# The inverse column transform as two products of 64 rows on two row groups, with one GELU for a pair of banks

## The chip, the cores and the metric

The kernel runs on the eight cores of one Trainium2 chip, one program on all, each on its own sixteen images, with nothing sent between cores. The metric is the device time of the slowest core, in microseconds (us).

## What is computed

A Fourier neural operator in four layers, then an attention block and a mixture of experts, of which the change touches nothing. All is in f32.

```python
def _spectral_conv(x, w):
    x_ft = jnp.fft.rfft2(x, norm='ortho')
    out = jnp.einsum('bixy,ioxy->boxy', x_ft[:, :, :M1, :M2], w.astype(x_ft.dtype))
    ...
    return jnp.fft.irfft2(out_ft, s=(H, W), norm='ortho')
...
for sw, cw, cb in (...):                      # four layers
    x1 = _spectral_conv(x, sw)
    x2 = jnp.einsum('bchw,oc->bohw', x, cw) + cb[None, :, None, None]
    x = _gelu(x1 + x2)
x = _gelu(x @ fc1_w + fc1_b)
```

An image is 64 x 64 with 32 channels; 20 x 20 modes are kept. M1 and M2 are 20.

## The kernel before

The x of a core lies in on-chip memory for the whole time: 128 partitions are four image pairs by 32 channels, and the free dimension is two halves ("octets") of 8192 words, each ordered by row h (64), image of the pair i (2) and column w (64). So 512 words are four rows of two images, and 1024 are eight rows.

A layer on TensorE is: the transform over the width (L870) and over the height (L890), the mixing of channels mode by mode (L913), then back: `back_over_h` (L928), which makes Z in 32 steps of 16 matmuls, 16 steps for each octet, and `finish` (L948), which makes x of the next layer. A bank of `finish` holds 512 columns: `channels(n)` (L934) starts it with the product of `cw` and the old x (the 1x1 convolution, 512 moving columns), and four matmuls add the inverse transform over the width. For these the stationary operand is 128 columns of Z (128 rows: the real and imaginary modes of image 0 in the first 64 rows, those of image 1 in the last 64), and the moving one is the table `back_w`, 128 x 128, which is not zero only in two blocks of 64 x 64 on its diagonal. An f32 matmul appears in the profile as two records, each with a load of the stationary operand (PEld).

ScalarE takes each finished bank, applies GELU with the bias `cb` (L1050) and writes it over the old x. `x_ready` counts banks. The banks of `finish` are a ring of five, `OUT_RING`; for the first five of an octet `channels` runs ahead of the loop. VectorE (L1162) and ScalarE (L1048) copy the steps of L928 in turn from a ring of three banks, `Z_RING`, to Z. The order on TensorE's queue is written out by hand: five `channels`, the 16 steps of octet 0 and two of octet 1, `finish(0)`, 14 steps, five `channels`, `finish(1)`. Before the first step of L928 TensorE waits for DMAs that bring the mixed modes (`V`) in place; SyncE and GpSimd (POOL) issue these.

The next layer begins with sums of x (L280, POOL) and transposes (L1086, VectorE), which wait on `x_ready`. Those of the last quarter of x need the last bank. Behind the last layer comes fc1 (L989), whose matmuls have 64 rows and work in pairs on the two halves of the array, into a pair of banks each, with one GELU of 1024 columns for the pair (L1058).

Of the kernel before, what the change touches and what calls it, by code (L numbers as in the profile page):

```python
# [9 lines left out]
ACT = mybir.ActivationFunctionType  # L10
# [58 lines left out]
def build(nc, t, out):  # L69
    with ExitStack() as ctx:  # L70
# [27 lines left out]
        x = take(OCTS * OCT)  # L98
# [86 lines left out]
        def bank(i):  # L185
            return ps[:, i, :]


        Y_RING, F2_RING, S_RING, Z_RING = (2, 3, 6, 7), (4, 5, 1, 7), (0, 2, 3, 6), (2, 3, 1)
        OUT_RING = (4, 5, 6, 7, 0)  # L190
        AHEAD = len(OUT_RING)
        HID_RING, EX_RING, TP_BANKS = (0, 1, 2, 4), (3, 5, 6), ((0, 7), (6, 0), (6, 0))

        WARM_FIRST = 4
        WARM = (3, 1, 11, 3, 1, 4, 1, 1)
        FC1_PAIRS, FC2_BANK = (6, 4, 0), 2

        def fc_block(n):

# [12 lines left out]
        def bank8(i):  # L212
            return ps[:, i, :].rearrange("p (h w) -> p h w", h=8)
# [88 lines left out]
        def z_step(n):  # L302

            qd, k = divmod(n, 8)
            dst = Z[0:VR, :].rearrange("p (h r o) -> p h r o", h=HW, r=J)[:, :, qd % 2::2]
            return dst[:, :, :, 4 * k:4 * k + 4], bank(Z_RING[n % 3])[0:VR, :].rearrange("p (o r h) -> p h r o", o=4, r=2)

        def load_v(eng, l, first, gate):

# [513 lines left out]
        def _(pe):  # L823
# [27 lines left out]
            for l in range(LAYERS):  # L851
# [64 lines left out]
                def back_over_h(qd, steps=range(8)):  # L916

                    for i, count in enumerate((SP_V, 8 - SP_V)):
                        pe.wait_ge(v_loaded[4 * i + qd], 16 * count * (l + 1))
                    for k in steps:  # L920
                        n = 8 * qd + k
                        if n >= 3:

                            pe.wait_ge(z_dve if n % 2 else z_act, l * 16 + (n - 1) // 2)
                        for c in range(4):
                            for part in range(4):
                                c0 = part * 640 + (4 * k + c) * MODES
                                m = mm(bank(Z_RING[n % 3])[32 * part:32 * part + 32, 128 * c:128 * c + 128],  # L928
                                       V[qd][:, c0:c0 + 32], back_h, start=True, stop=True)
                        m.then_inc(z_ps, 1)  # L930

                def channels(n):

                    mm(bank(OUT_RING[n % 5]), cw, x[:, 512 * n:512 * n + 512], start=True, stop=False)  # L934

                def finish(o):

                    pe.wait_ge(z_dve, l * 16 + 8 * (o + 1))
                    pe.wait_ge(z_act, l * 16 + 8 * (o + 1))
                    for k in range(16):  # L940
                        n = 16 * o + k
                        if k >= AHEAD:

                            pe.wait_ge(x_ready, l * 32 + 24 + n - AHEAD + 1)
                            channels(n)
                        for h in range(4):
                            z0 = (4 * k + h) * 128
                            m = mm(bank(OUT_RING[n % 5])[:, 128 * h:128 * h + 128], Z[0:VR, z0:z0 + 128],  # L948
                                   back_w[0:VR, :], start=False, stop=h == 3)
                        m.then_inc(o_ps, 1)  # L950

                pe.wait_ge(layer_w, l * 16 + 16)
                for n in range(AHEAD):
                    if n == 2:

                        pe.wait_ge(s_sb, l * 15 + 15)
                    channels(n)
                back_over_h(0)
                back_over_h(1)

                back_over_h(2, range(2))
                finish(0)
                back_over_h(2, range(2, 8))
                back_over_h(3)
                for n in range(16, 16 + AHEAD):
                    pe.wait_ge(x_ready, l * 32 + 24 + n - AHEAD + 1)
                    channels(n)
                finish(1)

            def fc2(n):  # L970
# [11 lines left out]
            for v in range(2 * G):  # L982

                if v < 3:
                    pe.wait_ge(x_ready, (149, 152, 150)[v])
                else:
                    pe.wait_ge(g_sb, v - 2)
                for half in range(2):
                    ins = mm(bank(FC1_PAIRS[v % 3] + half), fc1_w[own(half)], fc_x(2 * v + half), start=True, stop=True)  # L989
                ins.then_inc(fc1_ps, 1)  # L990
                if v % 2 and v >= 3:
                    for m in range(2 * v - 6, 2 * v - 2):
                        fc2(m)
# [5 lines left out]
        def _(act):  # L999
# [15 lines left out]
            for l in range(LAYERS):  # L1015

                act.wait_ge(consts, 16 * NCONST)
                if l:
                    act.wait_ge(w_spread, l * 13)
                for n in range(32):  # L1020
                    u, k = divmod(n, 8)
                    act.wait_ge(y_ps, l * 32 + n + 1)
                    dst = Y[:, k * 1280:(k + 1) * 1280].rearrange("p (k i w) -> p k i w", i=2, w=8)
                    src = bank(Y_RING[n % 4])[:, 0:320].rearrange("p (k i w) -> p k i w", i=2, w=2)
                    nc.scalar.activation(dst[:, :, :, 2 * u:2 * u + 2], src, ACT.Identity).then_inc(y_sb, 1)  # L1025
                    if l == 0 and n < 8 * OCTS - FC0_FIRST:
                        x0(FC0_FIRST + n)

                act.wait_ge(quads_loaded, 16)
                act.wait_ge(staged[1], l * 16 + 16)  # L1030
                act.wait_ge(f2_ps, l * 12 + 10)
                spread(7, by_act=True)
                for n in range(15):
                    tt, a = divmod(n, 5)
                    if n == 4:
                        act.wait_ge(staged[2], l * 16 + 16)
                        act.wait_ge(mix_ps, l * 15 + 3)
                        spread(12, by_act=True)
                    act.wait_ge(s_sb, l * 15 + n + 1)
                    nc.scalar.mul(s_part(Sn, tt, a), s_part(S, tt, a), -1.0).then_inc(sn_sb, 1)  # L1040
                act.wait_ge(layer_w, l * 16 + 16)
                for n in range(32):
                    if n % 16 == 0:

                        for m in range(n + 1, n + 16, 2):
                            act.wait_ge(z_ps, l * 32 + m + 1)
                            dst, src = z_step(m)
                            nc.scalar.activation(dst, src, ACT.Identity).then_inc(z_act, 1)  # L1048
                    act.wait_ge(o_ps, l * 32 + n + 1)
                    nc.scalar.activation(x[:, 512 * n:512 * n + 512], bank(OUT_RING[n % 5]), ACT.Gelu,  # L1050
                                         bias=cb).then_inc(x_ready, 1)
            for v in range(2 * G):
                act.wait_ge(fc1_ps, v + 1)
                if v >= 4:
# [195 lines left out]
```

## Time and profile before

| | |
|---|---|
| time, median of 3 runs | 765.08 us (764.02 to 768.67) |
| the profiled execution | 767.96 us |
| its span on the slowest core (4) | 766.1 us |
| spans of the other cores | 755.2 to 763.2 us |
| TensorE: matmuls / weight loads busy | 653.6 us (85%) / 504.0 us (66%) |
| ScalarE, POOL, VectorE busy | 301.7 / 279.4 / 268.2 us |
| DMA | 26.99 MB, mean 35 GB/s |

The profile is of one execution, on the slowest core. PE stands for TensorE's matmuls, PEld for its loads of the stationary operand, ACT for ScalarE, DVE for VectorE. In a timeline a row may merge several instructions of one kind: it then has the start of the first, the time to the end of the last, and their count. In a shape such as 64*128 the first number is the rows and the second the columns of the stationary operand; what follows is partitions by columns that are streamed.

### The profile page before, as it was taken

The page shows a single profiled execution, that of the slowest core. Times are in us where ns is not written, and L with a number is a line of the kernel's source. Part 1 is how long each engine was busy: PE and PEld are TensorE (multiplying, and loading weights), DVE is VectorE, ACT ScalarE, POOL GpSimd, SP SyncE. Part 2 cuts the span into 40 slices and gives each one's busy share as a digit, 9 for nine tenths or more (in the row PEclk, how much of TensorE's full clock was granted, in tenths as well). Part 3 has the DMA queues.
Part 4 walks back from the last instruction along what each step waited for, and adds up shares of the span by engine and source line. Part 5 has one row for each costly group of instructions (what it writes and reads, how often), then busy time and mean ns, then how long its engine had stood idle before and what let it go on. Part 6 is the DMA issues. An engine that isn't in the chain of part 4 may idle for free.

```text
span 766.1 us, 21993 instructions; the slowest of 8 cores (755.2 to 766.1 us)
## 1 busy us (share of the span) xinstructions
PE 653.6 (85%) x10189; PEld 504.0 (66%) x10189; DVE 268.2 (35%) x431; ACT 301.7 (39%) x526; POOL 279.4 (36%) x193
## 2 busy tenths in 40 slices
PE   4567885999979499999885999989499999998995
PEld 1236865888779287878865887779297774323563
DVE  3488451113166120315451113257020200028556
ACT  1355231433462124336331443562134346774342
POOL 2388190046394502645580056384400000014001
PEclk7688997999999889999997999999899999999888
DMA  3300126000001530000126000001520110000000
GB/s 92 123 1 3 40 54 170 6 2 3 1 3 58 111 99 1 4 1 3 40 49 164 18 2 3 1 15 46 118 58 0 33 73 1 1 0 1 0 1 14
DMA packets 11168, 26.99 MB, mean 35 GB/s; under 512 B 3076, under 2 KB 4612, under 8 KB 10916
## 3 DMA queue, kind: packets, MB, share of 16 engines
q1 hardware_dynamic: 7940, 20.65, 9.4%
q0 software_dynamic: 3136, 4.93, 3.4%
q8 instruction: 80, 1.31, 0.7%
q14 instruction: 12, 0.10, 0.0%
HBM read 12.20 MB, written 0.26 MB: 16 GB/s over the span
## 4 chain that ended last, share of the span: by engine, by line
PE 67%; DVE 9%; DMA 8%; POOL 7%; issue 4%; SPq 4%; ACT 0%; DVEq 0%; POOLq 0%
PE ps L928 16%; PE ps L948 15%; PE ps L934 12%; PE ps L890 7%; DMA modes<-modes 5%; POOL modes L280 5%; PE ps L989 4%; PE ps L870 4%; DMA arena<-x 3%; SPq L320 2%; PE ps L975 2%; PE ps L913 2%; DVE arena L1086 2%; DVE modes L280 2%; PE ps L379 1%
## 5 line engine op out<-in xcount | busy, mean ns | idle before, releaser
L280 POOL TENSOR_TENSOR modes<-arena 128x1024 f32<-128x1024 f32 x56 | 133.6, 2422 | 202.8 <-ACT arena L1050 166.1
L948 PEld LDWEIGHTS ps<-arena 128*128 128x128 f32 x1024 | 129.1, 192 | 44.8 <-issue 44.8
L1050 ACT ACTIVATE arena<-ps,arena 128x512 f32<-128x512 f32 x128 | 88.0, 687 | 126.8 <-PE ps L948 126.8
L948 PE MATMUL ps<-arena 128*128 128x128 f32 x1024 | 130.2, 275 | 0.0
L934 PE MATMUL ps<-arena 128*128 128x512 f32 x256 | 128.3, 604 | 0.0
L1162 DVE COPY arena<-ps 128x512 f32<-128x512 f32 x64 | 44.2, 691 | 234.7 <-PE ps L928 131.3
L1086 DVE STREAM_TRANSPOSE arena<-modes 128x1024 f32<-128x1024 f32 x64 | 75.1, 1219 | 85.2 <-ACT arena L1050 73.7
L870 PE MATMUL ps<-arena 128*64 128x80 f32 x2048 | 82.2, 246 | 26.1 <-DVE arena L1086 26.1
L928 PE MATMUL ps<-arena,modes 128*32 128x128 f32 x2048 | 68.2, 301 | 39.4 <-DMA modes<-modes 37.6
L870 PEld LDWEIGHTS ps<-arena 128*64 128x64 f32 x2048 | 79.8, 149 | 29.9 <-DVE arena L1086 21.2
L928 PEld LDWEIGHTS ps<-arena,modes 128*32 128x32 f32 x2048 | 64.4, 123 | 45.5 <-DMA modes<-modes 40.9
L1048 ACT ACTIVATE arena<-ps 128x512 f32<-128x512 f32 x64 | 38.2, 597 | 139.9 <-PE ps L928 139.9
L1025 ACT ACTIVATE modes<-ps 128x320 f32<-128x320 f32 x128 | 61.7, 483 | 44.7 <-PE ps L870 37.4
L928 PE MATMUL ps<-arena 128*32 128x128 f32 x2048 | 58.0, 273 | 1.1 <-issue 1.1
L928 PEld LDWEIGHTS ps<-arena 128*32 128x32 f32 x2048 | 55.9, 110 | 2.0 <-issue 1.4
L890 PE MATMUL ps<-arena,modes 128*64 128x80 f32 x1280 | 53.8, 233 | 0.0
L934 PEld LDWEIGHTS ps<-arena 128*128 128x128 f32 x256 | 41.8, 194 | 17.6 <-issue 17.2
L890 PEld LDWEIGHTS ps<-arena,modes 128*64 128x64 f32 x1280 | 53.4, 137 | 0.0
L530 POOL TENSOR_TENSOR parts<-arena 128x512 fp32r<-128x512 f32 x2 | 2.5, 1261 | 139.0 <-DVE modes L1169 139.0
L295 POOL TENSOR_TENSOR modes<-arena 128x1024 f32<-128x1024 f32 x16 | 29.8, 1895 | 51.6 <-PE ps L890 51.6
L295 POOL TENSOR_TENSOR arena<-arena 128x1024 f32<-128x1024 f32 x20 | 40.4, 2059 | 0.0
L1058 ACT ACTIVATE arena<-ps,arena 128x1024 f32<-128x1024 f32 x32 | 33.8, 1112 | 11.2 <-PE ps L989 11.2
(145 smaller groups left out, 578.5 us busy)
## 6 DMA issues: line engine op xcount, KB each, us to landing
arena<-sw SPq DMA_DIRECT2D x8, 640.0 KB, 4.3
modes<-modes SPq DMA_DIRECT2D x40, 100.0 KB
arena<-modes SPq DMA_DIRECT2D x40, 100.0 KB
arena<-x SPq DMA_DIRECT2D x5, 512.0 KB
modes<-modes POOLq DMA_DIRECT2D x24, 100.0 KB, 5.3
arena<-modes POOLq DMA_DIRECT2D x24, 100.0 KB, 6.4
arena<-tail_w SPq DMA_DIRECT2D x1, 1804.5 KB, 7.8
modes<-sw SPq DMA_DIRECT2D x4, 320.0 KB, 3.9
```

What stands on the lines that cost most here:

```text
L280: ops.tensor_tensor(halves[e % 6].rearrange("p (h w) -> p h w", w=32), src[:, 0], src[:, 1], ALU.subtract if odd else ALU.add).then_inc(do ...
L295: nc.gpsimd.tensor_tensor(dst, src.to_broadcast([128, 8, Q, CH]), own.to_broadcast([128, 8, Q, CH]), ALU.mult).then_inc(w_spread, 1)
L870: m = mm(o[p:p + 64, :, odd], T[u % 2][:, c0 + p // 64:c0 + 128:2], over_w[:, 80 * odd:80 * odd + 80], start=True, stop=True)
L890: m = mm(bank(F2_RING[n % 4])[p:p + 64, 2 * KR * c:2 * KR * c + 2 * KR], Y[:, c0:c0 + 64], over_h[:, 2 * KR * ri:2 * KR * ri + 2 * KR], st ...
L928: m = mm(bank(Z_RING[n % 3])[32 * part:32 * part + 32, 128 * c:128 * c + 128], V[qd][:, c0:c0 + 32], back_h, start=True, stop=True)
L934: mm(bank(OUT_RING[n % 5]), cw, x[:, 512 * n:512 * n + 512], start=True, stop=False)
L948: m = mm(bank(OUT_RING[n % 5])[:, 128 * h:128 * h + 128], Z[0:VR, z0:z0 + 128], back_w[0:VR, :], start=False, stop=h == 3)
L1025: nc.scalar.activation(dst[:, :, :, 2 * u:2 * u + 2], src, ACT.Identity).then_inc(y_sb, 1)
L1048: nc.scalar.activation(dst, src, ACT.Identity).then_inc(z_act, 1)
L1050: nc.scalar.activation(x[:, 512 * n:512 * n + 512], bank(OUT_RING[n % 5]), ACT.Gelu, bias=cb).then_inc(x_ready, 1)
L1086: nc.vector.transpose(dst, src).then_inc(t_sb, 1)
L1162: nc.vector.tensor_copy(dst, src).then_inc(z_dve, 1)
```

## The change

`finish` works on pairs of banks, (4, 5) and (6, 7), of 1024 columns, eight rows of x of both images. Bank i of the pair holds image i, so `channels` reads x with a stride, twice for each pair. For each of the eight rows there are two matmuls: rows 0 to 63 of Z with the first block of `back_w` into the first bank, rows 64 to 127 with the second block into the second. They have 64 rows, 128 columns and 64 moving columns, and the zeros of `back_w` are no longer multiplied. One GELU takes both banks, counts 2, and puts the images back in turn in its destination. For two pairs, not five banks, `channels` runs ahead; for octet 1 the first is issued before the last 12 steps of L928 and the second behind them. `Z_RING` gets a fourth bank, and four steps of octet 1, not two, run ahead of `finish(0)`. The first pairs of fc1 change places to fit.

```diff
-        Y_RING, F2_RING, S_RING, Z_RING = (2, 3, 6, 7), (4, 5, 1, 7), (0, 2, 3, 6), (2, 3, 1)
-        OUT_RING = (4, 5, 6, 7, 0)
-        AHEAD = len(OUT_RING)
+        Y_RING, F2_RING, S_RING, Z_RING = (2, 3, 6, 7), (4, 5, 1, 7), (0, 2, 3, 6), (2, 3, 1, 0)
+        OUT_PAIRS = (4, 6)
...
-                        if n >= 3:
-
-                            pe.wait_ge(z_dve if n % 2 else z_act, l * 16 + (n - 1) // 2)
+                        if n >= 4:
+
+                            pe.wait_ge(z_act if n % 2 else z_dve, l * 16 + n // 2 - 1)
...
                 def channels(n):
 
-                    mm(bank(OUT_RING[n % 5]), cw, x[:, 512 * n:512 * n + 512], start=True, stop=False)
+                    for i in range(2):
+                        mm(bank8(OUT_PAIRS[n % 2] + i), cw, xcols(n, i), start=True, stop=False)
...
-                    for k in range(16):
-                        n = 16 * o + k
-                        if k >= AHEAD:
-
-                            pe.wait_ge(x_ready, l * 32 + 24 + n - AHEAD + 1)
+                    for k in range(8):
+                        n = 8 * o + k
+                        if k >= 2:
+
+                            pe.wait_ge(x_ready, l * 32 + 24 + 2 * n - 2)
                             channels(n)
-                        for h in range(4):
-                            z0 = (4 * k + h) * 128
-                            m = mm(bank(OUT_RING[n % 5])[:, 128 * h:128 * h + 128], Z[0:VR, z0:z0 + 128],
-                                   back_w[0:VR, :], start=False, stop=h == 3)
-                        m.then_inc(o_ps, 1)
+                        for h in range(8):
+                            z0 = (8 * k + h) * 128
+                            for i in range(2):
+                                q = slice(64 * i, 64 * i + 64)
+                                m = mm(bank(OUT_PAIRS[n % 2] + i)[:, 64 * h:64 * h + 64], Z[q, z0:z0 + 128],
+                                       back_w[q, q], start=False, stop=h == 7)
+                        m.then_inc(o_ps, 2)
 
                 pe.wait_ge(layer_w, l * 16 + 16)
-                for n in range(AHEAD):
-                    if n == 2:
-
-                        pe.wait_ge(s_sb, l * 15 + 15)
-                    channels(n)
+                channels(0)
+                pe.wait_ge(s_sb, l * 15 + 15)
+                channels(1)
                 back_over_h(0)
                 back_over_h(1)
 
-                back_over_h(2, range(2))
+                back_over_h(2, range(4))
                 finish(0)
-                back_over_h(2, range(2, 8))
+                pe.wait_ge(x_ready, l * 32 + 24 + 14)
+                channels(8)
+                back_over_h(2, range(4, 8))
                 back_over_h(3)
-                for n in range(16, 16 + AHEAD):
-                    pe.wait_ge(x_ready, l * 32 + 24 + n - AHEAD + 1)
-                    channels(n)
+                pe.wait_ge(x_ready, l * 32 + 24 + 16)
+                channels(9)
                 finish(1)
...
-                    act.wait_ge(o_ps, l * 32 + n + 1)
-                    nc.scalar.activation(x[:, 512 * n:512 * n + 512], bank(OUT_RING[n % 5]), ACT.Gelu,
-                                         bias=cb).then_inc(x_ready, 1)
+                    act.wait_ge(o_ps, l * 32 + 2 * n + 2)
+                    b = OUT_PAIRS[n % 2]
+                    dst = x[:, 1024 * n:1024 * n + 1024].rearrange("p (h i w) -> p h i w", i=2, w=HW)
+                    src = ps[:, b:b + 2, :].rearrange("p i (h w) -> p h i w", w=HW)
+                    nc.scalar.activation(dst, src, ACT.Gelu, bias=cb).then_inc(x_ready, 2)
```

## Rows read from the trace of the kernel before

**Rows 1.** The page, part 1: busy us (share of the span) xinstructions
```profile
PE 653.6 (85%) x10189; PEld 504.0 (66%) x10189; DVE 268.2 (35%) x431; ACT 301.7 (39%) x526; POOL 279.4 (36%) x193
```

**Rows 2.** The page, part 4: shares of the span in the last chain
```profile
PE ps L928 16%; PE ps L948 15%; PE ps L934 12%; PE ps L890 7%; DMA modes<-modes 5%; POOL modes L280 5%; PE ps L989 4%; PE ps L870 4%; DMA arena<-x 3%; SPq L320 2%; PE ps L975 2%; PE ps L913 2%; DVE arena L1086 2%; DVE modes L280 2%; PE ps L379 1%
```

**Rows 3.** The chain in order of time, layer 0: start us, us, what
```profile
142.95 4.66 PE ps L948 x40
...
148.47 0.89 PE ps L948 x8
150.22 0.89 PE ps L948 x8
...
166.88 12.37 PE ps L928 x448
179.24 4.49 PE ps L934 x10
```

**Rows 4.** Windows on `finish`, first and last of eight: busy us (xcount), clock, DMA
```profile
142.90:166.80 23.90, 23.90 (x151) 18.53 (x150) 0.00 (x0) 10.55 (x16) 4.67 (x2) 1.00 0.01 1
...
614.20:638.00 23.80, 23.80 (x153) 18.42 (x151) 0.00 (x0) 10.31 (x15) 0.00 (x0) 1.00 0.09 35
```

**Rows 5.** Timeline, end of layer 0: start, us, what, [idle before <-releaser]
```profile
207.39 4.65 PE L870 MATMUL ps<-arena 128*64 128x80 f32 x128
207.50 0.69 ACT L1050 ACTIVATE arena<-ps,arena 128x512 f32<-128x512 f32 x1 [1.06 <-PE ps L948]
208.22 4.62 DVE L1086 STREAM_TRANSPOSE arena<-modes 128x1024 f32<-128x1024 f32 x4 [24.56 <-ACT arena L1050]
```

**Rows 6.** Timeline: loads of L948, and L934 with its loads
```profile
142.88 4.54 PEld L948 LDWEIGHTS ps<-arena 128*128 128x128 f32 x40 [0.20 <-issue]
...
179.17 4.56 PE L934 MATMUL ps<-arena 128*128 128x512 f32 x10
...
179.71 0.19 PEld L934 LDWEIGHTS ps<-arena 128*128 128x128 f32 x1 [0.24 <-issue]
180.14 0.19 PEld L934 LDWEIGHTS ps<-arena 128*128 128x128 f32 x1 [0.24 <-issue]
```

**Rows 7.** Timeline, tail: matmuls with 64 (L419) and 8 (L433) moving columns
```profile
722.63 1.76 PEld L419 LDWEIGHTS ps<-arena 128*128 128x128 f32 x15
...
736.84 3.98 PE L433 MATMUL ps<-arena 128*128 128x8 f32 x31
```

**Rows 8.** Timeline: from L948 to fc1 (L989), and a later part of fc1
```profile
636.95 1.05 PE L948 MATMUL ps<-arena 128*128 128x128 f32 x8
637.93 0.30 PEld L989 LDWEIGHTS ps<-arena,modes 64*128 64x128 f32 x4
...
642.56 0.30 PEld L989 LDWEIGHTS ps<-arena,modes 64*128 64x128 f32 x4 [0.84 <-ACT arena L1058]
...
642.56 1.99 PE L989 MATMUL ps<-arena,modes 64*128 64x512 f32 x8
```

**Rows 9.** Timeline: loads of L913, from 128 to 64 rows
```profile
104.87 0.29 PEld L913 LDWEIGHTS ps<-arena 64*32 64x32 f32 x16 [0.20 <-issue]
```

**Rows 10.** Timeline of PE around the wait for V, layer 0
```profile
108.09 6.25 PE L934 MATMUL ps<-arena 128*128 128x512 f32 x10
122.96 2.36 PE L928 MATMUL ps<-arena,modes 128*32 128x128 f32 x40 [8.61 <-DMA modes<-modes]
```

**Rows 11.** Groups by line and shape, xcount | busy us, mean ns | idle before
```profile
L948 PE MATMUL ps<-arena 128*128 128x128 f32 x1024 | 130.2, 275 | 0.0
...
L1050 ACT ACTIVATE arena<-ps,arena 128x512 f32<-128x512 f32 x128 | 88.0, 687 | 126.8 <-PE ps L948 126.8
...
L1058 ACT ACTIVATE arena<-ps,arena 128x1024 f32<-128x1024 f32 x32 | 33.8, 1112 | 11.2 <-PE ps L989 11.2
...
L1009 ACT ACTIVATE arena<-ps,arena 128x512 f32<-128x512 f32 x28 | 17.8, 689 | 14.8 <-DVE arena L1097 7.9 <-PE ps L847 6.9
```

**Rows 12.** Windows on L419 and L433, with the granted clock
```profile
722.90:726.40 3.50, 3.50 (x34) 3.50 (x33) 0.47 (x1) 2.08 (x3) 0.00 (x0) 1.00 0.00 0
...
737.00:740.80 3.80, 3.80 (x32) 3.80 (x32) 1.61 (x3) 1.35 (x2) 0.00 (x0) 0.88 0.02 4
```

More of the change, by code:

```diff
@@ L195, in build @@
         WARM = (3, 1, 11, 3, 1, 4, 1, 1)
-        FC1_PAIRS, FC2_BANK = (6, 4, 0), 2
+        FC1_PAIRS, FC2_BANK = (0, 4, 6), 2
         def fc_block(n):
@@ L305, in z_step @@
             dst = Z[0:VR, :].rearrange("p (h r o) -> p h r o", h=HW, r=J)[:, :, qd % 2::2]
-            return dst[:, :, :, 4 * k:4 * k + 4], bank(Z_RING[n % 3])[0:VR, :].rearrange("p (o r h) -> p h r o", o=4, r=2)
+            return dst[:, :, :, 4 * k:4 * k + 4], bank(Z_RING[n % 4])[0:VR, :].rearrange("p (o r h) -> p h r o", o=4, r=2)
         def load_v(eng, l, first, gate):
@@ L927, in back_over_h @@
                                 c0 = part * 640 + (4 * k + c) * MODES
-                                m = mm(bank(Z_RING[n % 3])[32 * part:32 * part + 32, 128 * c:128 * c + 128],
+                                m = mm(bank(Z_RING[n % 4])[32 * part:32 * part + 32, 128 * c:128 * c + 128],
                                        V[qd][:, c0:c0 + 32], back_h, start=True, stop=True)
@@ L984, in _ @@
                 if v < 3:
-                    pe.wait_ge(x_ready, (149, 152, 150)[v])
+                    pe.wait_ge(x_ready, (148, 150, 152)[v])
                 else:
@@ L1041, in _ @@
                 act.wait_ge(layer_w, l * 16 + 16)
-                for n in range(32):
-                    if n % 16 == 0:
-                        for m in range(n + 1, n + 16, 2):
+                for n in range(16):
+                    if n % 8 == 0:
+                        for m in range(2 * n + 1, 2 * n + 16, 2):
                             act.wait_ge(z_ps, l * 32 + m + 1)
```

## The prediction

> **What bounds the kernel now.** I read the page first. TensorE is the busiest engine by far [rows 1], and in the chain that ended last the two largest shares belong to L928 (the transform back over the height) and L948 (the one back over the width, which is changed), and L934 (the channel product) is third [rows 2]. So work added to or taken from these three lines moves the end, unless something else is late next.
>
> The chain in order of time shows one layer as a cycle. TensorE waits for the DMAs of V, runs 18 steps of L928, then the first 16 banks of L948 and L934, then 14 more steps of L928, five channel products, and the other 16 banks [rows 3]. In such a stretch (142.95 to 166.88, then again from 179.24 + 4.49 = 183.73 to about 207.4 us) every bank comes 1.75 us after the one before it (148.47, 150.22). The windows on all eight such stretches (two in each of four layers) show TensorE busy without a gap at granted clock 1.00, that is at 2.4 GHz, and ScalarE busy for 10.3 of 23.8 us [rows 4]. So ScalarE does not set the pace there: one GELU for a pair can't gain anything inside the stretch.
>
> After the last GELU of a layer comes VectorE's transpose of the next layer and then POOL's half sums [rows 5]; the length of that last GELU is on the path, once a layer.
>
> **What a bank costs now.** The timeline of a stretch gives three numbers [rows 6]. (a) 40 loads of 128 columns take 4.54 us and each shows 0.19: (4.54 - 0.19) / 39 = 0.1115 us from one to the next. A matmul on f32 shows as two records, each with its own load, so 128 moving columns cost 0.223 us. (b) The channel product's records of 512 columns follow each other by 0.429 us (4.56 us for 10, the last of which shows some 0.6 to its end; the loads are at 179.71 and 180.14), so one bank costs 0.857. (c) A bank is 8 x 0.1115 + 2 x 0.429 = 1.75 us, which is the step in the chain; two banks are 3.50.
>
> **The change, part by part.** *The products.* Two banks took 16 records with 128 moving columns; now they take 32 with 64 rows and 64 moving columns, in 16 pairs, one for each row group. The streaming of a pair is half of what a record took. But every record still loads 128 columns of Z as its stationary operand, and the loads must be priced too. Three rows price them. In the tail, L419 is a row of 128-column loads with 64 moving columns: 15 loads in 1.76 us, so (1.76 - 0.19) / 14 = 0.112 us each [rows 7]. That is the price of 128 moving columns, although half of them are streamed: the load sets it. L433, with 8 moving columns, is no cheaper (31 records in 3.98 us) [rows 7]. In fc1 (L989), whose operands have the shape in question (64 rows on 128 columns, two row groups), four loads take 0.30 us in all: one after the other it would be 3 x 0.11 + 0.19 = 0.52, in twos it is 0.11 + 0.19. Eight records of 512 columns take 1.99 us, where one after the other it would be 7 x 0.429 + 0.59 = 3.59: loads and products of the two groups run side by side [rows 8]. And the second load of a group still comes 0.11 us after its first, so 64 rows load no faster than 128. So a pair should cost one load, 0.1115 us, and 16 pairs 1.78 us: exactly what the 16 records of two banks take now. The gain in streaming is lost to the loads. The bounds: 0.056 us a pair if the streaming set the pace (half of 0.1115), 0.223 if the loads of the two groups went one after the other. I take 0.1115 since both L419 and L989 point to it.
>
> The Trainium skill, "TensorE: Matmul & The Clock Gate", section LDWEIGHTS, speaks against the change: a load takes its column count over 1.2 GHz and the rows don't matter. An estimate by it is 0.107 us a pair, 16 pairs 1.71 us against the 1.78 of the rows, the same verdict.
>
> *The switches.* Now all of a stretch has one shape, 128 rows by 128 columns. After the change the channel product keeps it and the products have 64 rows. What a change of shape costs is in the passage from L948 to L989: the last L948 record, 0.275 us long, starts at 636.95 + 1.05 - 0.275 = 637.73 us, and the first load of L989 at 637.93, 0.20 later instead of at once [rows 8, 11]. The record streams for 0.11 of that, and for 0.09 the array runs empty; then the load (0.11) is bare as well. When only the number of rows changes (L913, 128 to 64 rows at 32 columns) the load has the same 0.20 us of idle before it [rows 9], so the row count alone is enough. A switch behind a channel product thus costs 0.09 + 0.11 = 0.20 us. One behind a pair costs 0.05 streaming + 0.09 + 0.11 = 0.25 where the next step would have come after 0.11, so 0.14. Together 0.34 for each pair of banks with its channel products in between: 3.50 becomes 3.84 us. There are 6 of these in each stretch (the first two pairs have their channel products done ahead), 8 stretches, 48 in all: 48 x 0.34 = 16.3 us. Below it is nothing, if there is no emptying between these two shapes.
>
> *Between the stretches.* Channels(8) now stands between the first stretch and L928, and channels(9) between L928 and the second. The first adds 0.14 and the second 0.20 over the switches that are there today: 4 x 0.34 = 1.4 us. Against that, the last products pass to fc1 in one shape, 0.2 less, once.
>
> *Channel products ahead.* Today five banks are done before the DMAs of V land (10 records from 108.09 us on, then 8.6 us of idle) [rows 10], now four. The fifth comes behind the wait: 4 x 0.857 = 3.4 us. In the second stretch it moves, but stays on the path, and costs nothing. If the wait for V weren't there it would be the same work, and cost nothing in the first either.
>
> *GELU of a pair.* 32 of 128x1024 in fc1 take 1.112 us, one bank 0.687; a strided destination costs nothing (0.689 in L1009) [rows 11]. In a stretch it must fit into the 3.84 us until the pair's banks are wanted again; it does. For the first two pairs there is only the other pair's 1.78 us, and 1.11 with some 0.2 of latency still fits. At the end of a layer it adds 1.112 - 0.687 = 0.42: 4 x 0.42 = 1.7 us, hidden by nothing, since VectorE's transposes wait for it (idle 24.56 us until L1050) [rows 5].
>
> *The ring of four, and four steps of L928 ahead.* Costed at nothing. The 14 steps of L928 in the second part run at 12.37 / 448 = 0.0276 us a record without a gap [rows 3], so the ring of three held nothing up there; the added steps ahead are taken from behind. Behind finish(0), ScalarE has the longer GELU before its first copy of the new half, but channels(8), 1.7 us, covers that.
>
> The sum: 16.3 + 1.4 - 0.2 + 3.4 + 1.7 = 22.6 us. The profiled execution took 767.96 us with a span of 766.1, so its span becomes 788.7 and its time 790.5; against the median of the runs, 765.08, that is 787.7 us, +3%.
>
> **The rivals.** *The streaming sets the pace* (faster): a pair costs 0.056 us, 64 x 16 x 0.0555 = 56.8 us less, 22.6 - 56.8: 731 us. It decides from the price of a pair: below 0.1115 - 22.6 / 1024 = 0.089 us the kernel gains. For it speaks L870, where two column groups reach 0.036 us a record with loads of 64 columns (128 in 4.65 us) [rows 5]; against it L419. 0.07. The Trainium skill, "TensorEngine Tiling (Array Packing)", section Theoretical Speedup, would have up to twice the speed where the contraction is 64 or less; that is this case.
>
> *No emptying between the two shapes*: 16.3 and 1.4 go, 765.1 + 4.9 = 770 us, within 1%. Against it the 0.20 us in L989 and in L913. 0.08.
>
> *The two groups' loads one after the other*: 0.223 a pair, 1024 x 0.1115 = 114 us more, 902 us. Against it the four loads in 0.30 us. 0.04; a part of it (pairs at 0.13, say, as each start of a pair lies a little after its partner's) would be up to 19 us, 807 us: 0.07.
>
> *The granted clock falls*, as the array now streams for about half of the time within a pair's products. L419 does that for 3.7 us at clock 1.00; L433, with almost no streaming, ends at a mean of 0.88 [rows 12]. If it fell for the first two pairs of each stretch, 3.6 us each at half speed, that were 8 x 3.6 = 29 us more, 817 us. 0.08.
>
> My forecast, loads setting the pace and emptied switches, has 0.66, and by itself it reaches from 780 (half of the switches hidden) to 797 (a pair at 0.12).
>
> **How the numbers follow.** More or less than 1% is about what a measurement of this kernel can tell from no change: 757.4 and 772.7 us. Faster: 0.07. Within 1%: the unemptied switches, 0.08. Slower: the rest, 0.85. The range leaves out the streaming rival, the serial loads, some of the clock's and of the unemptied case: 772 to 806 us.
>
> **What would show it.** In the profile after, L948 should have 2048 loads and records of 64 by 128, starting two by two, and each pair 0.11 us after the last; 0.06 or 0.22 would prove a rival. Between the last product of a pair of banks and the first load of L934 there should be idle time of about 0.09 us beyond the streaming, and again behind the channel products; the chain should show steps of 3.84 us. The stretches should last some 26.5 us instead of 23.8, at clock 1.00. L1050 should have 64 instructions near 1.11 us, and the last one before VectorE's transpose should be followed as closely as now. The forecast fails if the loads of 64 rows are quicker in a row than the few of L989 show, or if the pairs don't form.

## The result

The changed kernel takes 789.89 us (median of 4 runs, 788.26 to 793.07) against 764.55 us before (4 runs, 761.60 to 768.67): a ratio of 1.0313, 95% interval 1.0255 to 1.0371. It is slower by 25.3 us if the medians are subtracted, by 23.9 if one goes by the ratio; 787.7 had been forecast, in a range of 772 to 806. The spans of the eight cores are 779.8 to 786.4 us, where they were 755.2 to 766.1. In some executions the cores of one die had a lower granted clock and took some per cent longer, whatever the kernel; the medians and ratios in this document are of the others alone.

The page of the profile after, parts 1 and 4, which answer to [rows 1, 2]:

```profile
PE 671.1 (85%) x11213; PEld 502.6 (64%) x11213; DVE 266.3 (34%) x431; ACT 283.4 (36%) x462; POOL 279.6 (36%) x193
...
PE ps L927 16%; PE ps L950 15%; PE ps L934 14%; PE ps L889 6%; POOL modes L279 5%; DMA modes<-modes 5%; PE ps L990 4%; PE ps L869 3%; DMA arena<-x 3%; SPq L319 2%; DVE arena L1089 2%; PE ps L976 2%; PE ps L912 2%; DVE modes L279 2%; PE ps L392 1%
```

There are 1024 more matmul records on TensorE and 64 fewer instructions on ScalarE, whose busy time falls from 301.7 to 283.4 us. The products (now L950) keep their 15% of the chain though they stream half as many columns. The channel product (L934) grows from 12 to 14%, with the same number of records as before.

The chain in order of time, layer 0 of the profile after (compare [rows 3]):

```profile
146.92 1.93 PE ps L950 x32
148.85 1.91 PE ps L934 x4
150.76 1.93 PE ps L950 x32
152.70 1.91 PE ps L934 x4
```

A pair of banks now takes 1.93 + 1.91 = 3.84 us instead of 3.50. The timeline of the same stretch shows where it goes:

```profile
147.84 0.86 PEld L950 LDWEIGHTS ps<-arena 64*128 64x128 f32 x14
148.78 0.30 PEld L934 LDWEIGHTS ps<-arena 128*128 128x128 f32 x2
148.78 1.98 PE L934 MATMUL ps<-arena 128*128 128x512 f32 x4
148.96 1.11 ACT L1054 ACTIVATE arena<-ps,arena 128x1024 f32<-128x1024 f32 x1 [3.07 <-PE ps L950]
149.31 0.19 PEld L934 LDWEIGHTS ps<-arena 128*128 128x128 f32 x1 [0.24 <-issue]
149.74 0.19 PEld L934 LDWEIGHTS ps<-arena 128*128 128x128 f32 x1 [0.24 <-issue]
150.69 1.86 PEld L950 LDWEIGHTS ps<-arena 64*128 64x128 f32 x32 [0.76 <-issue]
150.69 2.00 PE L950 MATMUL ps<-arena 64*128 64x64 f32 x32
```

The 32 loads take 1.86 us in all. They start two by two, the second 0.007 us after the first, so (1.86 - 0.19) / 15 = 0.111 us lies between one pair and the next: the price of one load of 128 columns [rows 6, 7], with the loads of the two row groups side by side. Around the channel products the loads are late: the fourth load of L934 starts at 149.74, its matmul 0.43 later at 150.17, and the next load of L950 only at 150.69, 0.52 after that: 0.43 of streaming and 0.09 with nothing in flight. While L934 kept the shape of its neighbours, this load lay under the streaming.

The windows on the two stretches of layer 0, the first of which holds a wait that is new, then the rows of that wait and of the end of the layer:

```profile
140.38:169.90 29.52, 28.75 (x285) 19.57 (x284) 1.29 (x2) 10.68 (x11) 5.11 (x3) 1.00 0.01 2
182.40:209.40 27.00, 27.00 (x285) 19.05 (x286) 2.63 (x3) 7.79 (x7) 9.44 (x5) 1.00 0.00 1
```

```profile
142.47 1.28 ACT L1054 ACT_TABLE_LOAD   x1 [5.38 <-PE ps L950]
143.77 2.12 ACT L1054 ACTIVATE arena<-ps,arena 128x1024 f32<-128x1024 f32 x2
144.93 0.30 PEld L934 LDWEIGHTS ps<-arena 128*128 128x128 f32 x2 [0.90 <-ACT arena L1054]
...
209.43 1.12 ACT L1054 ACTIVATE arena<-ps,arena 128x1024 f32<-128x1024 f32 x1 [2.73 <-PE ps L950]
...
210.57 4.62 DVE L1089 STREAM_TRANSPOSE arena<-modes 128x1024 f32<-128x1024 f32 x4 [25.55 <-ACT arena L1054]
```

The clock stays at 1.00. In layer 0 alone, ScalarE loads a table (1.28 us) between the end of the first pair and its GELU, and TensorE waits some 0.8 us for that pair's banks. At the end of the layer VectorE starts 1.14 us after the last GELU does, where it was 0.72 [rows 5].

### The profile page after: what moved, and what is told of

Read it like the earlier page. It is cut to its first block, busy times and chain, and to the rows that moved or that the text cites. A ratio compares the mean times of both kernels' runs of the same rounds, so it can differ in the third digit from the quotient of the medians.

```text
span 786.4 us, 24041 instructions; the slowest of 8 cores (779.8 to 786.4 us)
## 1 busy us (share of the span) xinstructions
PE 671.1 (85%) x11213; PEld 502.6 (64%) x11213; DVE 266.3 (34%) x431; ACT 283.4 (36%) x462; POOL 279.6 (36%) x193
## 4 chain that ended last, share of the span: by engine, by line
PE 67%; DVE 10%; DMA 8%; POOL 7%; SPq 4%; issue 4%; ACT 1%; DVEq 0%; POOLq 0%; ACTq 0%
PE ps L927 16%; PE ps L950 15%; PE ps L934 14%; PE ps L889 6%; POOL modes L279 5%; DMA modes<-modes 5%; PE ps L990 4%; PE ps L869 3%; DMA arena<-x 3%; SPq L319 2%; DVE arena L1089 2%; PE ps L976 2%; PE ps L912 2%; DVE modes L279 2%; PE ps L392 1%
## 5 line engine op out<-in xcount | busy, mean ns | idle before, releaser
L279 POOL TENSOR_TENSOR modes<-arena 128x1024 f32<-128x1024 f32 x56 | 135.9, 2458 | 222.5 <-ACT arena L1054 182.9
L950 PEld LDWEIGHTS ps<-arena 64*128 64x128 f32 x2048 | 118.7, 188 | 40.2 <-issue 40.2
L1054 ACT ACTIVATE arena<-ps,arena 128x1024 f32<-128x1024 f32 x64 | 71.2, 1114 | 164.7 <-PE ps L950 164.7
L934 PE MATMUL ps<-arena 128*128 128x512 f32 x256 | 129.3, 631 | 0.8 <-ACT arena L1054 0.8
L950 PE MATMUL ps<-arena 64*128 64x64 f32 x2048 | 126.4, 275 | 0.0
L869 PE MATMUL ps<-arena 128*64 128x80 f32 x2048 | 83.8, 248 | 23.5 <-DVE arena L1089 23.5
L934 PEld LDWEIGHTS ps<-arena 128*128 128x128 f32 x256 | 44.9, 194 | 40.2 <-issue 35.5
L294 POOL TENSOR_TENSOR modes<-arena 128x1024 f32<-128x1024 f32 x16 | 29.8, 1892 | 50.8 <-PE ps L889 50.8
L1141 DVE COPY arena<-ps 128x320 f32<-128x320 f32 (+1 forms) x48 | 22.4, 479 | 46.9 <-PE ps L889 46.9
```

The lines of the kernel that those rows point to most:

```text
L279: ops.tensor_tensor(halves[e % 6].rearrange("p (h w) -> p h w", w=32), src[:, 0], src[:, 1], ALU.subtract if odd else ALU.add).then_inc(do ...
L294: nc.gpsimd.tensor_tensor(dst, src.to_broadcast([128, 8, Q, CH]), own.to_broadcast([128, 8, Q, CH]), ALU.mult).then_inc(w_spread, 1)
L869: m = mm(o[p:p + 64, :, odd], T[u % 2][:, c0 + p // 64:c0 + 128:2], over_w[:, 80 * odd:80 * odd + 80], start=True, stop=True)
L934: mm(bank8(OUT_PAIRS[n % 2] + i), cw, xcols(n, i), start=True, stop=False)
L950: m = mm(bank(OUT_PAIRS[n % 2] + i)[:, 64 * h:64 * h + 64], Z[q, z0:z0 + 128], back_w[q, q], start=False, stop=h == 7)
L1054: nc.scalar.activation(dst, src, ACT.Gelu, bias=cb).then_inc(x_ready, 2)
```

## The experiments

Beside the times, the trace gives a finer measure: the length of a stretch of products, from the start of its first to the start of its last record. The stretches hardly differ between cores. The table has the median of the eight cores in layer 1; "L928 ahead" goes from the first step of L928 to the first product, is the mean over the layers, and scatters by 2 us and more between cores. The times of the first two rows are those of the section before. Each ratio below compares with runs of the kernel before that were taken beside the experiment: their median is 767.5 us for the kernels with full rows, four ahead and the first two in quarters, 765.5 for the one with three ahead, and 766.3 (a single run) for the three kernels that leave work out.

| kernel | L928 ahead | first stretch | between | second stretch | time, us |
|---|---|---|---|---|---|
| before | 18.99 | 23.73 | 16.96 | 23.62 | 764.6 |
| changed | 20.83 | 26.59 | 14.65 | 26.59 | 789.9 |
| full rows | 20.82 | 24.58 | 14.36 | 24.48 | 773.3 |
| four ahead | 18.64 | 24.58 | 16.11 | 24.48 | 770.7 |
| quarters, full channels | 21.22 | 21.33 | 14.59 | 20.34 | 744.7 |
| quarters | 18.33 | 17.78 | 15.72 | 18.56 | 723.8 |
| quarters, three ahead | 19.79 | 16.79 | 15.69 | 18.56 | 722.8 |

**The row groups undone (full rows).** Pairs of banks, the GELU of a pair, the order and the rings stay as in the changed kernel; the products are again 128 by 128. With them a bank holds four rows of both images again, so `channels` reads x and the GELU writes it without a stride (not shown).

```diff
-                            for i in range(2):
-                                q = slice(64 * i, 64 * i + 64)
-                                m = mm(bank(OUT_PAIRS[n % 2] + i)[:, 64 * h:64 * h + 64], Z[q, z0:z0 + 128],
-                                       back_w[q, q], start=False, stop=h == 7)
+                            i, c = h // 4, 128 * (h % 4)
+                            m = mm(bank(OUT_PAIRS[n % 2] + i)[:, c:c + 128], Z[0:VR, z0:z0 + 128],
+                                   back_w[0:VR, :], start=False, stop=h % 4 == 3)
```

> The changed kernel with the row groups undone: pairs of banks, one GELU for a pair, the order of the steps, the ring of four and the two pairs of channel products ahead are kept, but a bank is again four rows of both images and its products have 128 rows and 128 moving columns. Theory (row groups and the switches they bring are most of the loss): 764.6 + 3.4 for the fifth channel product, + 1.7 for the longer last GELU, + 0.8 for the first GELU behind its table load = 770.5 us. Rival (pairs, ring and order are what costs): about 790 us.

Measured: 773.29 us, ratio to before 1.0104 (1.0055 to 1.0154), against 770.5 expected: 5.8 us over the median of the runs beside it and 8.7 over 764.6, where 5.9 had been expected. So 16.6 of the 25 us go with the row groups. The number of loads in a row is the same in both kernels (16 steps for a pair of banks), so their difference is the switches: 26.59 - 24.48 = 2.11 us in a second stretch with six of them, 0.35 each.

```profile
147.83 1.78 PE ps L949 x16
149.62 1.72 PE ps L934 x4
151.34 1.78 PE ps L949 x16
```

In the chain (layer 0, the columns as above) the products have 1.78 and the channel products 1.72 us, 0.15 and 0.19 less than in the changed kernel.

The stride went too, and could have been a part of the gain. It wasn't:

```profile
149.89 0.19 PEld L934 LDWEIGHTS ps<-arena 128*128 128x128 f32 x1 [0.24 <-issue]
150.32 0.19 PEld L934 LDWEIGHTS ps<-arena 128*128 128x128 f32 x1 [0.24 <-issue]
```

The channel products follow each other by 0.43 us without the stride, as they do with it (149.31 and 149.74 above), and the GELU of a pair takes 1.11 us in both kernels.

**Four channel products ahead.** The kernel before, with one output bank less (the indices modulo 5 become modulo 4); the order of the pairs of fc1 is that of the changed kernel.

```diff
-        OUT_RING = (4, 5, 6, 7, 0)
+        OUT_RING = (4, 5, 6, 7)
```

> The kernel before with a ring of four output banks instead of five, so that four channel products, not five, are done while the DMAs of V are awaited. Theory: the first stretch of each layer grows by one channel product, 0.857 us, 3.4 us in all: 768.0 us, and the second stretch keeps its length together with the five channel products ahead of it. Rival (the wait for V grows shorter or the product is hidden elsewhere): 764.6 us.

Measured: 770.73 us (8 runs), ratio 1.0047 (1.0010 to 1.0084), so by the ratio 3.6 us more than the kernel before, where 3.4 had been expected, and by the stretches 24.58 - 23.73 = 0.85 us in each layer. The second stretch grows by as much as the part between the stretches loses (0.86 and 0.85). The loss is that of one channel product that is no longer done while the DMAs of V are awaited.

**32 columns are streamed instead of 64.**

```diff
-                                m = mm(bank(OUT_PAIRS[n % 2] + i)[:, 64 * h:64 * h + 64], Z[q, z0:z0 + 128],
-                                       back_w[q, q], start=False, stop=h == 7)
+                                m = mm(bank(OUT_PAIRS[n % 2] + i)[:, 64 * h:64 * h + 32], Z[q, z0:z0 + 128],
+                                       back_w[q, 64 * i:64 * i + 32], start=False, stop=h == 7)
```

> The changed kernel with 32 instead of 64 moving columns in every product of finish; the transform back over the width is left out for half of the columns. The loads stay at 128 columns. Theory (the load sets the pace): the same step of 0.1115 us for a pair, pairs of banks 3.82 to 3.84 us apart, 789 us. Rival (streaming, or streaming and load in a row, sets it): 0.027 us less for each of 1024 steps, 762 us.

Measured: 809.28 and 842.88 us, where the theory had 789 and the rival 762; the total went against both. The step didn't change. The same 32 loads at full clock, and at half clock:

```profile
159.88 1.86 PEld L950 LDWEIGHTS ps<-arena 64*128 64x128 f32 x32 [0.76 <-issue]
...
144.64 3.50 PEld L950 LDWEIGHTS ps<-arena 64*128 64x128 f32 x32 [1.50 <-issue]
```

The first line is as in the changed kernel to the digit, and the stretches without a fall of the clock have 26.40 us against 26.59 (the last pair ahead of each of six switches streams 0.03 us less). So the streaming doesn't set the pace. The second line is the same work in the same profile 15 us earlier, at half the clock:

```profile
144.00:150.00 6.00, 6.00 (x35) 4.33 (x35) 0.00 (x0) 1.11 (x1) 0.00 (x0) 0.50 0.01 3
152.00:168.00 16.00, 16.00 (x154) 10.89 (x154) 0.00 (x0) 4.46 (x4) 4.66 (x2) 0.98 0.01 1
182.00:209.00 27.00, 27.00 (x181) 17.92 (x178) 4.44 (x4) 5.14 (x6) 11.22 (x6) 0.62 0.00 1
```

The third window is the second stretch of the layer: TensorE never idles in it, and the clock still has a mean of 0.62. With half the streaming, the granted clock falls to 0.50 (1.2 GHz) in parts of the stretches, at other places on each core, and this is what the total shows. The prediction had such a fall as a rival, for 64 columns. With 64 columns no stretch of the changed kernel, on any core, is longer than 26.6 us (27.4 with the table load), so it didn't happen there.

**64 columns are loaded instead of 128.** The channel product is written as two of 64 columns side by side.

```diff
-                                m = mm(bank(OUT_PAIRS[n % 2] + i)[:, 64 * h:64 * h + 64], Z[q, z0:z0 + 128],
+                                m = mm(bank(OUT_PAIRS[n % 2] + i)[0:64, 64 * h:64 * h + 64], Z[q, z0:z0 + 64],
```

> The changed kernel with 64 instead of 128 columns of Z as stationary operand, 64 moving columns as before; the transform back over the width is left out for the upper 64 partitions, and the channel product is written as two of 64 columns side by side, with the same streaming. Theory: a pair costs 0.058 us instead of 0.1115, 54.8 us less, of which 3.6 are given back where a pair waits for the GELU of the pair before: 739 us. Rival (a price per record or per row group, not per column loaded): 790 us.

Measured: 742.47 us (one run), against 739 expected.

```profile
149.71 1.01 PEld L951 LDWEIGHTS ps<-arena 64*64 64x64 f32 x32 [0.81 <-issue]
```

The same 32 loads in 1.01 us, (1.01 - 0.14) / 15 = 0.058 a pair, where a load shows some 0.14. Halving the streaming left the step alone, halving the load halved it. So with 64 columns streamed and 128 loaded, the load is what a pair costs.

**Both products on one row group.**

```diff
-                                q = slice(64 * i, 64 * i + 64)
+                                q = slice(0, 64)
```

> The changed kernel with both products of a pair on rows 0 to 63, so on one row group; the second image gets the transform of the first. Count and shape of the instructions stay. Theory (the loads of two row groups run side by side): now they come one after the other, 0.1115 us more for each of 1024 steps, 114 us: 904 us. Rival (they did not run side by side in the changed kernel either): no change, 790 us.

Measured: 1097.69 and 1098.08 us, 308 more than the changed kernel and far over the 114 expected. The timeline, and the windows on the same stretches:

```profile
146.07 2.87 PEld L950 LDWEIGHTS ps<-arena 64*128 64x128 f32 x25
...
159.68 4.60 PEld L950 LDWEIGHTS ps<-arena 64*128 64x128 f32 x21
```

```profile
146.20:148.80 2.60, 2.60 (x25) 2.60 (x25) 0.00 (x0) 0.00 (x0) 0.00 (x0) 1.00 0.00 0
...
160.00:164.00 4.00, 4.00 (x20) 4.00 (x21) 0.00 (x0) 0.00 (x0) 0.00 (x0) 0.50 0.01 4
```

At full clock a load now costs (2.87 - 0.19) / 24 = 0.112 us, so a pair 0.223: one group's loads come one after the other, and the row groups of the changed kernel had them side by side. At half clock a load shows 0.33, and the step is (4.60 - 0.33) / 20 = 0.2135. TensorE was busy throughout, but with products on rows 0 to 63 alone, and the clock, still 1.00 in the first of these windows, has a mean of 0.52 from 150 to 160 us:

```profile
150.00:160.00 10.00, 10.00 (x37) 7.34 (x36) 0.00 (x0) 3.11 (x3) 0.00 (x0) 0.52 0.00 0
```

The expectation had the mechanism, which accounts for 114 us, and left out that the clock would follow: the mean granted clock of the cores is 0.75 to 0.77, where it was 0.92 to 0.94 in the changed kernel, and the other 194 us come with it.

**Quarters, with the channel products in full shape.** If the load of 128 columns is the price, it can be cut: Z's 128 columns as two column groups of 64, beside the two row groups.

```diff
-                                m = mm(bank(OUT_PAIRS[n % 2] + i)[:, 64 * h:64 * h + 64], Z[q, z0:z0 + 128],
-                                       back_w[q, q], start=False, stop=h == 7)
+                                for j in range(2):
+                                    p = 64 * j
+                                    m = mm(bank(OUT_PAIRS[n % 2] + i)[p:p + 64, 64 * h:64 * h + 64],
+                                           Z[q, z0 + p:z0 + p + 64], back_w[q, q], start=False, stop=h == 7)
```

> As the changed kernel, but the products are cut into four of 64 rows by 64 columns; the channel product keeps its 128 by 128 shape, so the shapes still alternate. Theory: 54.8 us less for the products, but the first two pairs of a stretch are now closer together (0.93 us) than a GELU of 1.11 us with 0.2 us of latency, which gives some 0.45 us back eight times: 789.9 - 54.8 + 3.6 = 739 us. The switches stay, 0.34 us for each pair of banks. Rival (the price is that of a record, not of a load's columns): 790 us or more.

Measured: 744.65 us (3 runs, 742.91 to 748.17), ratio 0.9730 (0.9674 to 0.9786), against 739 expected.

```profile
151.52 1.02 PEld L952 LDWEIGHTS ps<-arena 64*64 64x64 f32 x64 [0.76 <-issue]
```

64 loads in 1.02 us: four go side by side, 0.059 us for each four. All of the reference is computed. A pair of banks takes 3.01 us (148.51 to 151.52 for its loads), 0.83 less than in the changed kernel, where 0.86 was expected. Of the 6 us that are missing, the first stretches have about 4: they are 1 us longer than the second ones (21.33 against 20.34). The chain shows it, on layer 0 of this kernel, and a row of the second stretch shows what would have been:

```profile
142.89 1.55 PE ps L952 x94
144.44 1.50 issue
```

```profile
179.08 1.96 PEld L952 LDWEIGHTS ps<-arena 64*64 64x64 f32 x128 [0.76 <-issue]
```

Behind 94 records in 1.55 us TensorE stands still for 1.50 us, and waits for nothing that the profile shows. The products of two pairs lie in one piece here. So do they in the second stretch, and there 128 loads run through in 1.96 us. The traces of the eight cores have such a stop, of 0.5 to 1.8 us, in 31 of the 32 first stretches and in none of the second. What differs is what comes ahead: 20 steps of L928 in the first, a channel product in the second.

**Quarters throughout.** The channel product too is cut, into its two blocks of 64 by 64 that aren't zero, so that the shape never changes in a stretch. Two row groups then write the same bank in turn, and the kernel puts a semaphore between the channel product and the products of a bank; a third pair of banks and channel products two pairs ahead are meant to keep TensorE from waiting for it. The fourth bank of the ring of L928 is kept, but two steps of octet 1 run ahead of `finish(0)` again, not four.

```diff
-        OUT_PAIRS = (4, 6)
+        OUT_PAIRS = (4, 6, 0)
+
+        def out_pair(n):
+            return OUT_PAIRS[n % 8 % 3]
...
-                        mm(bank8(OUT_PAIRS[n % 2] + i), cw, xcols(n, i), start=True, stop=False)
+                        for j in range(2):
+                            p = slice(64 * j, 64 * j + 64)
+                            m = mm(bank8(out_pair(n) + i)[p], cw[p, p], xcols(n, i)[p], start=True, stop=False)
+                    m.then_inc(c_ps, 1)
...
-                        if k >= 2:
-
-                            pe.wait_ge(x_ready, l * 32 + 24 + 2 * n - 2)
-                            channels(n)
+                        pe.wait_ge(c_ps, l * 16 + n + 1)
...
                         m.then_inc(o_ps, 2)
+                        if k < 6:
+                            if k >= 1:
+                                pe.wait_ge(x_ready, l * 32 + 24 + 2 * n)
+                            channels(n + 2)
...
-                back_over_h(2, range(4))
+                back_over_h(2, range(2))
```

(The products are cut as in the kernel before this one.)

> The products are cut once more, into four of 64 rows by 64 columns (two row groups by two column groups) with 64 moving columns, and the channel product into its two blocks of 64 by 64, so that a whole stretch of finish has one shape. A third pair of banks lets the channel products run two pairs ahead, with a semaphore between them and the products of the same banks. Theory (the 128-column load sets the price of a pair, a change of shape costs 0.34 us for a pair of banks): four products of one pass cost one load of 64 columns or one stream of 64, about 0.058 us instead of 0.1115, so 64 x 16 x 0.0535 = 54.8 us less; the switches go, 16.3 + 1.4 us: 789.9 - 72.5 = 717 us, pairs of banks 2.65 us apart instead of 3.84. Rival (a record costs 0.05 us or more whatever its shape, since there are now 4096 of them): no gain from the cut, 772 us or more. Rival (no emptying between shapes, only the loads matter): 735 us.

Measured: 723.80 us, ratio 0.9451 (0.9394 to 0.9509): faster than both kernels, and all of the reference is computed. 717 had been expected, so 66 of the 72.5 us came in the time, which is that of the slowest core; the mean span of the eight cores fell from 783.1 to 712.7, by 70.4. In the chain of layer 0, pairs of banks are 2.65 us apart, as expected:

```profile
147.42 0.97 PE ps L940 x6
150.07 0.97 PE ps L940 x6
152.72 0.97 PE ps L940 x6
```

```profile
148.54 0.14 PEld L956 LDWEIGHTS ps<-arena 64*64 64x64 f32 x2 [0.23 <-issue]
148.97 1.10 PE L956 MATMUL ps<-arena 64*64 64x64 f32 x60
```

A load of the products (L956) now starts at 148.54, under the streaming of the channel product, and nothing stands idle between the two, since they have one shape. A pair of banks with its channel products takes 0.36 us less than in the kernel with the channel products in full shape (3.01), the price of the switches a second time.

**Quarters, three pairs ahead.** The steps of L928 before the first stretch keep two banks, the other six hold channel products; a GELU of one column at the start of ScalarE's queue loads the table early.

```diff
+        def z_bank(n):
+            return Z_RING[n % 2 if n < 16 else n % 4]
...
                 channels(1)
+                channels(2)
...
+            nc.scalar.activation(early, fc0_b, ACT.Gelu)
```

> The kernel in quarters (64 by 64 products and channel products, three pairs of banks), and in addition three pairs of channel products, not two, are done while the DMAs of V are awaited; the first 16 steps of L928 then share two banks. In octet 0 the next channel products come behind the third pair. A GELU of one column at the start of ScalarE's queue takes the table load off the first stretch. Theory (a channel product ahead of the wait costs nothing, one behind it 0.857 us a bank): four times 1.715 us less, 6.9 in all, and up to 0.4 from the table load in layer 0: from 723.8 to 717 us; the first stretch of a layer 16.1 instead of 17.8 us. Rival (a ring of two banks holds the steps of L928 up: a copy of 0.69 us and its latency against a step of 0.87): the part from the first step of L928 to the first product grows from 18.3 by more than the 1.7 us that are gained, 724 us or more.

Measured: 722.83 us (4 runs), ratio 0.9444 (0.9387 to 0.9502), the time of the kernel in quarters. The theory fell. The rival named the right cause, but not all of it: L928 ahead takes 19.79 instead of 18.33 us, 1.46 more and not over 1.7, and the first stretch is shorter by 0.99, not by 1.7. On a ring of two, 64 records of L928 take 1.96 - 0.27 = 1.69 us to the start of the last, 0.027 each, but the steps between wait for the copy:

```profile
138.81 0.69 DVE L1179 COPY arena<-ps 128x512 f32<-128x512 f32 x1 [1.20 <-PE ps L933]
139.61 1.72 PEld L933 LDWEIGHTS ps<-arena 128*32 128x32 f32 x64 [0.27 <-issue]
139.64 1.96 PE L933 MATMUL ps<-arena 128*32 128x128 f32 x64
```

A copy that starts at 138.81 ends at 139.50, and the loads of the step behind it start at 139.61 after 0.27 us of idle. The first stretch has the same kind of stop as in the kernel with the channel products in full shape, in all 32 of these stretches, behind products of three pairs that now lie in one piece:

```profile
144.96 0.97 PE L958 MATMUL ps<-arena 64*64 64x64 f32 x50 [1.12 <-issue]
```

It takes back the rest of what was gained. The table load is out of the way: it is not in this stretch any more.

## Why the prediction was right, and what it missed

*The path.* Right: TensorE sets the pace of the stretches in both kernels, and what they gained in length the kernel lost.

*A pair of 64-row products costs one load of 128 columns.* Right: 0.1115 was taken, 0.111 measured. Three experiments confirm it from three sides: half the streaming 0.111, half the load 0.058, one row group 0.223. The rival in which the streaming sets the pace (731 us) and the one with the loads in a row (902 us) fall with that.

*A switch of shape.* Right in kind and nearly in size: 0.34 us for a pair of banks was taken from L989 and L913; 3.84 us a pair of banks was predicted and measured. Against the kernel with full rows it is 0.35, and 0.36 between the two kernels in quarters. With the channel product that each stretch now does itself (0.86), six switches make 2.90 us; the stretches grew by 2.86 and 2.97. The rival without emptying (770 us) falls with that: about its time is what the full rows have, 773.3, which have no switches.

*Between the stretches*: -1.77 for two moved steps, -0.86 for a channel product moved and +0.34 were implied, -2.29 in sum; 14.65 - 16.96 = -2.31 was measured.

*One channel product behind the wait*: 0.857 a layer was taken, 0.85 measured in the kernel with four ahead.

*The GELU of a pair*: +0.42 at the end of a layer, as predicted. *"For the first two pairs ... 1.11 with some 0.2 of latency still fits"* held in seven stretches and failed in the first of layer 0. There ScalarE loads the table of GELU behind the first pair of banks, and TensorE waits, 0.84 us by the length of this stretch (27.43 instead of 26.59 us). Before, the same load cost nothing. Here are its rows in the kernel before and in that with four ahead:

```profile
141.86 1.28 ACT L1050 ACT_TABLE_LOAD   x1
...
140.02 1.28 ACT L1050 ACT_TABLE_LOAD   x1
```

In both it comes right behind ScalarE's last copy, with no idle before it; in the kernel before that is 1.02 us ahead of the first product (142.88). In the changed kernel it comes only at 142.47, behind 5.38 us of idle that the end of the first pair ended, and so it does in the kernel with full rows (1.02 us more than in its other first stretches). The ring is not the cause, since with four banks it costs nothing either. It comes late in every kernel with the GELU of a pair, the last one aside, which loads the table early; why its place changes with that GELU, no run shows.

*The sum.* 22.6 us were predicted and 25.3 measured (789.89 - 764.55; 23.9 by the ratio, whose interval is 19.5 to 28.4 us). By the stretches, the four layers give 4 x (2.86 + 2.97 - 2.31) = 14.1 us, 7.4 for the longer L928 ahead of them (7.1 is that of two moved steps), 0.8 for the table and 1.7 for the last GELUs, 24.0 together. The 0.8 us of the table is the one term of these that the prediction did not have. What is left to 25.3, about 1 us, no row accounts for; the parts outside the stretches scatter by more than that from core to core.

*The clock.* The rival didn't come true for the changed kernel. Its mechanism is real: with 32 columns, or with one row group, the clock falls.

## What to carry to other kernels

Price a matmul by its streaming and by its load; in the rows of this case it cost the larger of the two. Where an f32 product loads 128 columns and streams 128, leaving out zeros in the streamed operand gained nothing until the load was cut too; here the two cuts together, into four of 64 by 64, took a pair of banks from 3.50 to 2.65 us. Keep one shape through a stretch, or price each change of it at the emptying of the array and a bare load, here 0.35 us for there and back. Ask of every matmul done ahead of a wait which bank it holds: one less was 0.85 us a layer. And look where a table load of ScalarE falls once its instructions wait for something else: here it moved onto the path for 0.84 us.

## What the runs showed of the hardware that was not expected

The load follows the granted clock like the streaming does: 0.112 us for 128 columns at 1.00 and 0.2135 at 0.50. The Trainium skill, "TensorE: Matmul & The Clock Gate", section LDWEIGHTS, gives columns over 1.2 GHz, 0.107 us; at full clock the trace agrees within 5%; at half clock it is twice that, and there the measurement decides.

The granted clock fell although TensorE did not wait: in the kernel with 32 columns streamed to 128 loaded it had a mean of 0.62 over a stretch of 27.00 us that was busy for 27.00, in the one with both products on rows 0 to 63 a mean of 0.52 over 10.00 us that were busy for 10.00. In the stretches of the changed kernel and in L419 [rows 7, 12], with 64 columns streamed to 128 loaded on all rows, it stayed at 1.00.

TensorE stopped for 0.5 to 1.8 us of "issue" in products of 64 by 64 that lie in one piece behind the steps of L928, in nearly every first stretch of two kernels, and ran through 128 loads of the same kind in 1.96 us behind a channel product. Elsewhere it is rare: five times in the eight traces of the kernel in quarters (0.4 to 3.0 us), four times in second stretches of the last kernel. So the density of the products alone doesn't bring the stop about. That TensorE waited for instructions to arrive would fit; it was not tested.

Four f32 loads of 64 by 64 on the four quarters of the array run as fast as two on two quarters: 64 in 1.02 us, against 32 in 1.01.
